# Which engine copies the odd head's row of maxima in a paired attention stage

### What is the reference?

```python
h = A.T[x] @ B.T * scaling                       # token table of rank 16
h = h + attn(layernorm(h))                       # 8 heads of 16
h = h + ffn(layernorm(h))                        # 3584 wide, int4 weights with group scales
# attn, for each sequence and head
scores = einsum('bhqd,bhkd->bhqk', q, k)
attn   = softmax(scores, axis=-1) / sqrt(128)
out    = einsum('bhsl,bhlv->bhsv', attn, v)
# ffn
y = (silu(x @ Wg.T) * (x @ Wu.T)) @ Wd.T
```

### Which lines change?

In odd slots of the paired units, the copy of the odd unit's 16 rows of the maximum is taken from VectorE, where it stood behind the two maxima of the slot, and given to ScalarE, behind the slot's fourth exponential. The even unit's copy stays on ScalarE, behind the third. The wait for `max_row` is the one that the even unit's copy has already done.

```diff
@@ scalar, head_slot @@
                     if row_units(u) and k == (2 if paired(u - 1) else 1):
                         act.wait_ge(maxrow_ps, rows_done(u - 1))
                         act.activation(qT[KS:KM, u - 1, :], bank(6)[KS:KM, :], ACT.Copy).then_inc(maxrow_made, 1)
+                    elif paired(u - 1) and row_units(u) and k == TB - 1:
+                        act.activation(qT[max_rows(u), u, :], bank(6)[max_rows(u), :], ACT.Copy)\
+                            .then_inc(oddrow_made, 1)
@@ vector, head_slot @@
                 for n in rounds(u):
                     top(n)
-                if paired(u - 1) and row_units(u):
-                    dve.wait_ge(maxrow_ps, rows_done(u))
-                    dve.tensor_copy(qT[max_rows(u), u, :], bank(6)[max_rows(u), :]).then_inc(oddrow_made, 1)
```

### What did one profiled run look like?

The page is one execution under the profiler, slowest core; times in us unless marked ns, Lnnn a source line. Parts: engine busy times, 40 slices in busy tenths (PEclk is TensorE's granted clock), DMA queues, the critical chain, the costliest instruction groups (busy, mean ns, idle before and its releaser), DMA issues.

```text
span 1405.8 us, 20860 instructions
## 1 busy us (share of the span) xinstructions
PE 1375.3 (98%) x6708; PEld 627.8 (45%) x6708; DVE 982.1 (70%) x1480; ACT 1069.6 (76%) x1163; POOL 371.0 (26%) x462
## 2 busy tenths in 40 slices
PE   8899899999999999999999999999999999999997
PEld 6322353444444444444444444444444444444445
DVE  6889782766766776776676677677667667767768
ACT  2687578778778778777877877877787787787783
POOL 6200152212222221221222222122122122222207
PEclk9999999999999999999999999999999999999999
DMA  5910143111101101101110110110110011011236
GB/s 130 225 27 31 45 165 106 43 33 46 40 20 45 45 30 45 45 20 40 45 45 30 45 45 15 45 45 30 45 45 30 30 45 45 30 45 63 102 120 239
DMA packets 35628, 82.98 MB, mean 59 GB/s; under 512 B 5844, under 2 KB 15805, under 8 KB 35594
## 3 DMA queue, kind: packets, MB, share of 16 engines
q1 hardware_dynamic: 35082, 82.41, 17.9%
q0 software_dynamic: 512, 0.13, 0.1%
HBM read 61.37 MB, written 20.71 MB: 58 GB/s over the span
## 4 chain that ended last, share of the span: by engine, by line
PE 91%; ACT 4%; DVE 3%; SPq 1%; issue 1%; DMA 1%; POOL 0%; DVEq 0%; ACTq 0%; POOLq 0%
PE banks L1587 27%; PE banks L1602 27%; PE banks L1603 27%; PE banks L1522 2%; PE banks L1433 2%; PE banks L1464 1%; ACT wreg L751 1%; DMA qkd<-hres 1%; PE banks L1535 1%; ACT hres L751 1%; PE banks L1387 1%; PE banks L1568 1%; PE banks L1520 1%; ACT banks L776 1%; DVE hres L1203 1%
## 5 line engine op out<-in xcount | busy, mean ns | idle before, releaser
L1203 DVE SCALAR_TENSOR_TENSOR hres<-banks,cur,hres 128x512 f32<-128x512 f32 x864 | 630.3, 749 | 315.6 <-PE banks L1587 314.9
L1602 PE MATMUL banks<-xT,wreg 128*128 128x512 f16 x1792 | 679.4, 379 | 2.7 <-ACT banks L776 1.5
L1603 PE MATMUL banks<-xT,wreg 128*128 128x512 f16 x1792 | 679.2, 379 | 0.0
L776 ACT ACTIVATE banks<-banks,cur 128x1024 f32<-128x1024 f32 x392 | 427.0, 1089 | 156.4 <-PE banks L1603 155.8
L1587 PE MATMUL banks<-zT,wreg 128*128 128x512 f16 x1792 | 532.8, 379 | 0.0
L779 ACT ACTIVATE banks<-banks,cur 128x1024 f32<-128x1024 f32 x392 | 427.0, 1089 | 79.0 <-PE banks L1603 78.6
L1602 PEld LDWEIGHTS banks<-xT,wreg 128*128 128x128 f16 x1792 | 175.1, 98 | 225.6 <-DVE sums L1219 9.9
L1587 PEld LDWEIGHTS banks<-zT,wreg 128*128 128x128 f16 x1792 | 175.4, 98 | 206.2
L1603 PEld LDWEIGHTS banks<-xT,wreg 128*128 128x128 f16 x1792 | 175.4, 98 | 204.9
L621 POOL CAST zT<-sums 128x512 f16<-128x512 f32 x112 | 68.5, 612 | 713.5 <-DVE sums L1219 713.5
L623 POOL TENSOR_TENSOR zT<-sums,zT 128x512 f16<-128x512 f32 x112 | 129.7, 1158 | 9.0
(11 more groups left out here) (165 smaller groups left out, 597.3 us busy)
## 6 DMA issues: line engine op xcount, KB each, us to landing
qst<-gu_q SPq DMA_DIRECT2D x56, 512.0 KB, 3.2
qst<-dn_q SPq DMA_DIRECT2D x28, 512.0 KB, 4.5
hkeep<-hres SPq DMA_DIRECT2D x16, 512.0 KB, 2.6
xT<-qkd SPq DMA_DIRECT2D x26, 192.0 KB, 4.7
xT<-hkeep SPq DMA_DIRECT2D x8, 512.0 KB, 7.1
out<-xT SPq DMA_DIRECT2D x16, 256.0 KB, 2.6
qkd<-hres SPq DMA_DIRECT2D x8, 384.0 KB, 4.8
wreg<-hkeep SPq DMA_DIRECT2D x5, 512.0 KB, 7.6
```

The lines of the kernel that those rows point to most:

```text
L776: act.activation(bank(0, 2), bank(0, 2), ACT.Copy, scale=cur[:, a, k:k + 1])\
L1203: dve.scalar_tensor_tensor(out=av, in0=ps, scalar=sc, in1=av, op0=ALU.mult, op1=ALU.add)\
L1602: pe.matmul(bank(2 * m + h), w, xT[:, 2 * p + h, k, 0, :], start=(k == 0), stop=False, skip_group_check=k > 0)
L1603: pe.matmul(bank(2 * m + h), w, xT[:, 2 * p + h, k, 1, :], start=False, stop=True, skip_group_check=k > 0)\
```

### How long did it take before?

| | before |
|---|---|
| time, median of 3 runs | 1412.28 us (1409.35 to 1413.95) |
| profiled execution, its own time | 1407.84 us |
| its span | 1405.8 us |
| TensorE matmuls busy | 1375.3 us, 98% |
| ScalarE busy | 1069.6 us, 76% |
| VectorE busy | 982.1 us, 70% |
| mean granted TensorE clock | 0.994 of full speed |
| 77.9 to 149.4 us (odd slots 9 to 31), mean of a pair of slots | 6.50 us |
| busy in such a pair: TensorE, VectorE, ScalarE | 6.12, 5.75, 5.17 us |

### Did it help?

The kernel needs nearly the same time, 0.21% more.

The change makes the kernel slightly slower. Over 20 runs of each, the changed kernel took 1413.13 us in the median (1411.32 to 1418.05) against 1412.22 us before (1407.79 to 1413.95). The ratio is 1.0021, 95% interval [1.0012, 1.003], which is 3.0 us (0.0021 x 1412) with an interval of 1.7 to 4.2 us. The two medians themselves lie only 0.9 us apart and the two means 2.5 us, so the runs settle the direction but not the size to a microsecond.

A forecast was written before the change was run, and what follows sets the result against it. Between 77 and 150 us a chain to and fro between TensorE and ScalarE was taken to bound the kernel. Copies adding 5.9 us, less 0.3 to 0.5 us for VectorE, gave net +5.5 us: 1417.8 us, range 1412.8 to 1420.8.

The forecast's parts named there:

- ScalarE's idle time at the end of the even slot can't absorb the copy: Even slot's end: ScalarE's 0.55 us idle at 88.03 ends with TensorE's next product, which shifts too, so it absorbs nothing.
- each copy costs 0.49 us: Between odd slot's fourth and even slot's first exponential: each new ScalarE copy costs 0.40 to 0.60 us, twelve 5.9 us.
- the three exponentials run back to back: Around the new copy's place ScalarE isn't idle; the last of three exponentials, at the even slot's second, releases TensorE's fourth score product.
- VectorE's relief gives back 0.3 to 0.5 us: At 110.86, where VectorE has extra work, one copy of 0.58 us is on the chain; removing it returns 0.3 to 0.5 us.
- The forecast's other side: Most copies fall into gaps during TensorE's first even-slot products, and earlier VectorE maxima shorten 104 to 117 us: near 1411.5 us.

### Why was the prediction right in direction and range, with one term too large?

In this part a pair is an odd and the next even slot of the attention's pipeline. The change adds one ScalarE copy to each of twelve pairs. In every second pair ScalarE also copies the sum of a group of heads. "The stretch" runs from the first to the last of ScalarE's older row copies in the odd slots, which is eleven pairs.

The forecast was 5.5 us more, 1417.8 us in a range of 1412.8 to 1420.8. The runs show 3.0 us more (1.7 to 4.2; the medians lie 0.9 us apart), and the traces 4.0 us from the first of these row copies to the feed-forward part. The measured 1413.13 us lies only 0.3 us above the range's lower end. The forecast's own sum, with its bounds of 0.40 to 0.60 us a copy and 0.3 to 0.5 us given back, runs from 1416.6 to 1419.2 us; the result is inside because the range was drawn wider than the sum, towards the case that most copies are hidden. That it fell inside is in part luck. The likelier outcome, slower by more than 0.3% (0.67), didn't come; 0.21% belongs to the one that had 0.28.

**The main cause.** ScalarE's new copy stands between the odd slot's fourth exponential and the even slot's first two. The second of these releases the even slot's fourth transposed score on TensorE, and behind that stand the eight products with the values. With the same copy on the same engine two exponentials later, the stretch took 71.92 us instead of 76.02 us (72.27 us before the change), and the kernel 0.9988 of the time before (0.9974 to 1.0003) instead of 1.0021. So it is the place of the copy, not ScalarE's added work of 12 x 0.57 us, that costs the time.

**That ScalarE's idle time at the end of the even slot can't absorb the copy: right.** The forecast said that these 0.55 us come too late, since they end with a product that shifts too. After the change that wait is 0.77 us, longer rather than shorter, and each pair is 0.31 or 0.42 us longer. With the copy moved to behind the second exponential, the two waits behind it took it in entirely: 0.23 us ahead of the third exponential and 0.55 us at the slot's end before, 0.45 us in all with the copy there, and the pair without a group's sum as long as before.

**That each copy costs 0.49 us, its distance in ScalarE's queue, because ScalarE is not idle there: too large, the step that failed.** The distance itself was right: 0.47 to 0.50 us in the changed kernel. The path was right too, as the lines below show. What was wrong is that the three exponentials run back to back: in the pairs without a group's sum ScalarE was waiting between the first and the second of them. One pair, each instruction by itself (L751 is the exponential, L756 the new copy, L1433 a transposed score, L1464 the products with the values). Before:

```profile
84.45 0.60 ACT L751 ACTIVATE hres<-banks 128x512 f32<-128x512 f32 x1
84.60 0.39 PE L1433 MATMUL banks<-xT 98*128 98x512 bf16 x1
...
85.08 0.60 ACT L751 ACTIVATE hres<-banks 128x512 f32<-128x512 f32 x1
...
85.58 0.59 ACT L751 ACTIVATE hres<-banks 128x512 f32<-128x512 f32 x1
...
86.22 0.10 PEld L1433 LDWEIGHTS banks<-xT 98*128 98x128 bf16 x1 [0.16 <-ACT hres L751]
...
86.54 0.16 PEld L1464 LDWEIGHTS banks<-wreg,hres 128*32 128x32 f32 x8 [0.23 <-issue]
...
87.54 0.39 PE L1433 MATMUL banks<-xT 112*128 112x512 bf16 x1
...
88.03 1.68 ACT L751 ACTIVATE hres<-banks 128x512 f32<-128x512 f32 x3 [0.55 <-PE banks L1433]
```

After:

```profile
88.85 0.60 ACT L751 ACTIVATE hres<-banks 128x512 f32<-128x512 f32 x1
...
88.99 0.39 PE L1433 MATMUL banks<-xT 98*128 98x512 bf16 x1
...
89.35 0.57 ACT L756 ACTIVATE xT<-banks 16x512 bf16<-16x512 f32 x1
...
89.82 0.57 ACT L751 ACTIVATE hres<-banks 128x512 f32<-128x512 f32 x1
...
90.30 0.57 ACT L751 ACTIVATE hres<-banks 128x512 f32<-128x512 f32 x1
...
90.92 0.10 PEld L1433 LDWEIGHTS banks<-xT 98*128 98x128 bf16 x1 [0.38 <-ACT hres L751]
...
91.24 0.16 PEld L1464 LDWEIGHTS banks<-wreg,hres 128*32 128x32 f32 x8 [0.23 <-issue]
```

In both, the weight load of the fourth transposed score (86.22, 90.92) comes 0.05 us after the even slot's second exponential has ended (86.17, 90.87), and the loads of the products with the values 0.32 us after that. So ScalarE's second exponential sets when these products start, before the change and after it, and TensorE hides nothing.

The hidden part lies on ScalarE. Before, the even slot's first exponential starts 0.63 us after the odd slot's fourth, where the next one follows after 0.49 us: its transposed score ends at 84.99, and it starts 0.10 us later, just as the exponential at 88.03 does behind its score (87.54 to 87.93), and that one is listed as waiting. After, that score has been ready for 0.44 us (89.38 to 89.82), and the copy stands where ScalarE had waited. That hides 0.13 us. Another 0.04 us are gained because the two exponentials behind the copy take 0.57 us and start 0.48 us apart, instead of 0.59 to 0.60 us and 0.49 us. From the fourth exponential's start to the second one's end it is 1.71 us before and 2.02 us after, 0.31 us more, as each such pair is longer: 6.08 us became 6.39 us.

In the pairs with a group's sum ScalarE copies that sum in the same place and waited for nothing there before, so nothing of the copy is hidden; the 0.05 us by which it costs less than its distance are a shorter second exponential. Before and after:

```profile
91.98 0.62 ACT L751 ACTIVATE wreg<-banks 128x512 f32<-128x512 f32 x1
...
97.16 0.57 ACT L751 ACTIVATE wreg<-banks 128x512 f32<-128x512 f32 x1
```

Here 6.92 us became 7.34 to 7.35 us. Six pairs of each kind give 6 x 0.43 + 6 x 0.31 = 4.4 us instead of 5.9. With the copy made twice in the same place the second one cost 0.48 to 0.49 us per pair in both kinds, its whole distance, as there was no wait left to hide in.

**That VectorE's relief gives back 0.3 to 0.5 us: right at its low end.** In the one pair where VectorE had extra work its copy was on the chain of work that ended last, and that pair took 6.42 us where its like took 6.08. With ScalarE's copy out of the way the relief was worth 0.35 us over all pairs; beside ScalarE's copy, with VectorE made to copy as much as before, 0.28 us. In the other pairs it was worth nothing.

**The sum.** 4.4 less 0.3 to 0.35 is 4.1 us, and the traces show 4.0 us from the first row copy to the start of the feed-forward part, which is as long as before. The time's own 3.0 us agree within the interval; which of the two is nearer stays open. The forecast's other side, that most of the copies fall into gaps and the time ends near 1411.5 us, did not come about: 0.05 to 0.18 us of each 0.49 were saved. No row gives the 1411.5 us.

**What was not the change.** The profiled execution is 9.7 us longer than the one before. 4.0 us of that lie ahead of the first changed instruction, where TensorE had a clock of 0.51 from 66 to 72 us. In a second trace of the same kernel that part took 77.45 us instead of 80.89, and the stretch 76.05 us again. Another 1.7 us lie behind the feed-forward part, where the clock was 0.92 against 0.97. That this belongs to the execution and not to the change isn't shown as well: the last part took 33.5 us in all five traces of kernels built on the changed one and 31.8 us in the two that keep VectorE's copy of the row. It doesn't count as the change's cost all the same, since the kernel with the copy two exponentials later has these 33.5 us too and took 0.9988 of the time before, at most 1.0003 of it: 0.4 us longer.

### What carries over to other kernels?

Work that is moved to an engine with idle time is free only if it stands where that engine waits, behind the last result that another engine needs from it; two instructions later in the same queue made 4 us of difference here. An engine can be waiting where the profile shows almost no idle time: look at the distance from start to start (0.63 us here, where the next instruction followed after 0.49), and take what is more than the queue's own distance off the price of work that is put there. Don't take the chain that ended last for the whole answer either. In this stretch it runs over TensorE before the change, since the modelled end of a product (85.97 plus 0.39 is 86.36 us) lies behind the next weight load (86.22); the load itself follows ScalarE's exponential by the same 0.05 us before and after. Cut the spans of two traces into stretches at instructions that both have before their difference is put down to a change.

### What did the runs show of the hardware that was not expected?

An activation of 512 columns that reads partitions 0 to 15 or all 128 takes 0.57 to 0.60 us in the changed kernel's paired slots, and the next one, where it waits for nothing, starts 0.47 to 0.50 us after it; the two overlap by about 0.1 us. The Trainium skill says the same in "ScalarE: Activation LUTs", section "What ACT_TABLE_LOAD costs": activations back to back overlap by about 93 ns. The traces agree with it only in part. A copy of the same 16 x 512 that read partitions 32 to 47 started 0.62 us after the instruction ahead of it, and the next followed after 0.60 us; the copy that reads partitions 96 and 97 is followed after 0.61 to 0.62 us in every trace. There was no overlap in these cases, and with the copy from partitions 32 to 47 and VectorE's copy kept, the eleven pairs took 79.31 us; with the copy from partitions 0 to 15 and VectorE copying as much, 76.30 us. VectorE's reading of the same bank isn't enough as the cause, since beside it a copy from partitions 0 to 15 kept its 0.47 to 0.49 us, though VectorE read partitions 64 to 79 there and 0 to 15 in the other run. That the partitions which ScalarE reads decide is the likeliest reading; it was not tried by itself.
